# Mamba stage: ScalarE copies the first spare bank between the two halves of the next unit's decays

## The reference, cut to the stage that is changed

A decoder of two layers on x (8 batches x 100 tokens x 128) with a context of 8 x 1444 x 128. Its first operation is a bidirectional Mamba block; the second is a cross attention whose keys and values come from the context.

## Time and profile before

| | |
|---|---|
| median of 3 runs | 1030.12 us (1027.02 to 1030.46) |
| profiled execution | 1027.33 us, its span 1025.5 us |
| busy PE / DVE / ACT / POOL | 91% / 68% / 58% / 40% |
| decays, L448 ACT, x128 | 74.4 us, 593 ns each; idle before them 33.4 us |
| weighings, L703 DVE, x64 | 61.7 us, 964 ns each; idle before them 2.8 us |
| additions to y, L313 PE, x256 | 96.3 us |

### The profile page before, as it was taken

One profiled execution on the slowest core, in us unless ns is written; L12 is line 12 of the kernel. 1 busy time (PEld: TensorE's weight loads), 2 busy tenths in 40 slices (PEclk: granted clock), 3 DMA queues, 4 the chain that ended last, 5 costly groups with the idle time before them and its releaser, 6 DMA issues.

```text
span 1025.5 us, 16449 instructions
## 1 busy us (share of the span) xinstructions
PE 934.7 (91%) x5558; PEld 556.4 (54%) x5558; DVE 692.4 (68%) x1083; ACT 589.8 (58%) x1165; POOL 411.5 (40%) x263
## 2 busy tenths in 40 slices
PE   6789999997799999999887978999999999998776
PEld 3345555552255555555444535776776777765444
DVE  3799889986977887775036626857857857842352
ACT  3577868764477777778745754454454454443354
POOL 3697657643101111100010110775775775764000
PEclk9899999996699999999998995999999999999998
DMA  2467687847365544541030002110100110000000
GB/s 68 156 232 271 221 275 233 311 158 221 78 193 134 141 110 117 133 101 46 2 99 1 1 1 61 57 30 32 55 29 32 55 29 7 23 1 0 1 1 17
DMA packets 54006, 95.67 MB, mean 93 GB/s; under 512 B 12001, under 2 KB 36481, under 8 KB 53810
## 3 DMA queue, kind: packets, MB, share of 16 engines
q1 hardware_dynamic: 48002, 71.79, 24.2%
q10 hardware_dynamic: 5936, 23.00, 6.2%
HBM read 78.01 MB, written 16.68 MB: 92 GB/s over the span
## 4 chain that ended last, share of the span: by engine, by line
PE 60%; DVE 7%; ACT 6%; issue 4%; POOL 2%; DMA 1%; POOLq 0%; ACTq 0%; DVEq 0%
PE ps L1469 11%; PE ps L1492 10%; PE ps L871 8%; PE ps L898 7%; PE ps L840 6%; PE ps L1436 4%; PE ps L931 3%; DVE arena L1016 2%; PE ps L1238 2%; ACT arena L1335 2%; PE ps L1449 2%; POOL arena L1581 1%; PE ps L1510 1%; DVE arena L1284 1%; PE ps L880 1%
## 5 line engine op out<-in xcount | busy, mean ns | idle before, releaser
L1581 POOL TENSOR_TENSOR arena<-arena 128x800 f32<-128x800 f32 x96 | 184.8, 1925 | 113.2 <-ACT arena L1553 112.4
L957 ACT ACTIVATE arena<-ps 128x400 f32<-128x400 f32 (+1 forms) x384 | 167.2, 503 | 60.0 <-PE ps L898 57.1
L996 DVE TENSOR_REDUCE arena<-ps 128x1 f32<-128x512 f32 (+3 forms) x273 | 162.2, 652 | 39.5 <-PE ps L840 36.4
L1553 ACT ACTIVATE arena<-arena 128x400 f32<-128x400 f32 x192 | 101.0, 536 | 133.6 <-DVE arena L1615 133.4
L1615 DVE TENSOR_TENSOR arena<-ps,arena 128x400 f32<-128x400 f32 x192 | 106.4, 568 | 88.5 <-PE ps L1492 88.5
L1469 PE MATMUL ps<-arena 128*128 128x400 f32 (+1 forms) x384 | 150.6, 501 | 0.4 <-issue 0.4
L582 POOL TENSOR_TENSOR arena<-arena 128x800 f32<-128x800 f32 x63 | 118.2, 1893 | 37.8 <-DVE arena L692 20.0
L840 PE MATMUL ps<-arena 128*128 128x512 bf16 (+3 forms) x312 | 122.6, 403 | 7.2 <-DVE arena L969 3.2
L692 DVE TENSOR_TENSOR_SCAN arena<-ps,arena 128x400 f32<-128x400 f32 x128 | 119.6, 977 | 11.6 <-ACT ps L448 5.1
L898 PE MATMUL ps<-arena 97*128 97x200 bf16 (+1 forms) x768 | 116.9, 251 | 0.0
L313 PE MATMUL ps<-arena,weights_mamba 128*128 128x400 f32 x256 | 96.3, 499 | 0.0
(11 more groups left out here) (211 smaller groups left out, 1332.8 us busy)
## 6 DMA issues: line engine op xcount, KB each, us to landing
arena<-b_rows SPq DMA_DIRECT2D x64, 400.0 KB, 4.2
arena<-k_parts SPq DMA_DIRECT2D x48, 192.0 KB, 4.0
k_parts<-arena ACTq DMA_DIRECT2D x8, 1083.0 KB, 6.9
arena<-k_parts SPq DMA_DIRECT2D x48, 169.0 KB, 3.5
v_rows<-arena ACTq DMA_DIRECT2D x8, 816.0 KB, 10.8
arena<-v_rows SPq DMA_DIRECT2D x8, 816.0 KB, 6.5
ctxT<-ctx_t ACTq DMA_DIRECT2D x8, 722.0 KB, 9.6
ctxT<-ctx_t SPq DMA_DIRECT2D x8, 722.0 KB, 4.2
```

Source lines behind the costliest of these rows:

```text
L957: nc.scalar.activation(PT[kt % 2][0:n, g * HT:(g + 1) * HT], PS[0:n, QK_BANKS[g], 0:HT], ACT.Exp).then_inc(exp_done, 1)
L996: nc.vector.tensor_reduce(MX[0:m, t, c:c + 1], PS[0:m, max_bank(unit), 0:KC[c][1]], X_AXIS, ALU.max).then_inc(mx_read, 1)
L1581: nc.gpsimd.tensor_tensor(DS[0:n, :], PT5[kt % 2][0:n, :], (ZERO if kt == 0 else DS)[0:n, :], ALU.add).then_inc(ds5, 1)
```

```diff
             for s in range(UNITS1):
-                if s + 1 < UNITS1:
-                    for j in range(2):
+                for j in range(2):
+                    if s + 1 < UNITS1:
                         decay(s + 1, j)
-                for j in range(2):
                     contexts(s, j)
                 side_users(s)
                 act_transfers(s)
```

## The result

| | before | after |
|---|---|---|
| median of 11 runs | 1028.76 us (1023.08 to 1030.89) | 1034.12 us (1029.78 to 1041.04) |
| ratio | | 1.0056, 95% interval 1.0033 to 1.0080 |
| profiled execution, span | 1027.33 us, 1025.5 us | 1034.03 us, 1032.2 us |
| first VectorE instruction behind the Mamba stage (L147) starts at | 233.5 us | 239.4 us |

The kernel became slower by 0.56%, 5.4 us by the medians. (The change removes one line, so L692 of before is L691, L703 is L702.)

The account below looks back on a forecast made before the run. VectorE was taken to pace the Mamba stage at 2.84 us per unit. Long fills cost 12 us, more where TensorE lags (2 us at one unit), less an unsized allowance for TensorE catching up: 10 us net, 1040 us, range 1031 to 1052.

Parts of the forecast that it names:

- What paces the stage: Mamba stage: VectorE sets the pace, two scans of about 0.94 us and one weighing of 0.96 us, 2.84 us per unit.
- No loss in a plain unit: Units with a short L356 fill: second decay ready near 134.0 us, its scan due at 134.16 us, 0.2 us to spare.
- Long fills, 8 batches x 3 turns x 0.5 us = 12 us: Bank 0 fills in three turns of seven take 0.6 to 0.8 us longer, so scans come 0.4 to 0.6 us late.
- Where TensorE lags it is worse: Copy L513 at 149.01 us would delay the decay behind it; scan ends near 151.3 us, weighing began at 149.35: 2 us lost.
- The rival, 1026 us by a better use of the gap between the decays: Copies fill ScalarE's 0.3 us wait between decays; most of 5.1 us returns. No own chance; within 0.5% 0.14, faster beyond 0.06.
- an allowance: Whole stage: stalled VectorE lets TensorE catch up, and some weighings waited for TensorE anyway; unsized, total taken as 10 us net.

## Why the prediction was right, and where its sum was off

The stage runs in 64 units. In each VectorE makes a pair of scans, each fed by one decay of ScalarE, and one weighing (the product with C); TensorE fills the spare banks in turns 0 to 6, over and over. A long fill of bank 0 is a float32 key product (turns 0 and 3) or the eight value matmuls (turn 6); the other turns have one short matmul.

**The main cause, shown.** ScalarE's second decay was put behind a copy that has to wait for TensorE to fill spare bank 0, and where that fill ends late the decay reaches VectorE, which paces the stage, too late. With the new order in the turns with a short fill only, the kernel took 1026.63 us against 1028.95 us (ratio 0.9974, interval 0.9957 to 0.9991) and its stage grew by 0.3 us, beside 1.7 us behind one slow DMA issue of that execution; with it in the turns with a long fill only, it took 1035.12 us (ratio 1.0046, interval 1.0030 to 1.0063) and the stage grew by 6.1 us, as with the full change (6.0). With the full change and the value fill moved ahead of TensorE's additions, it took 1031.13 us where the changed kernel took 1034.12 us, and its stage grew by 2.7 us instead of 6.0.

**What paces the stage: right.** VectorE needs 2.84 us per unit, two scans and a weighing, and the unbroken units kept exactly that in both traces. The changed kernel lost its 6.0 us in steps, nearly all at units where a scan waited for a decay: 11.0 us of such waits against 5.1 before.

**No loss in a plain unit: right.** The forecast left 0.2 us to spare behind a short fill; in the trace of the changed kernel the second decay ended at 136.32 us and its scan was due at 136.49 us. With the new order in these turns alone, 31 units, the stage grew by 0.3 us. One of them stepped by 0.9 us, the one where TensorE comes late from the eight skip matmuls, and two units on 0.8 us of that were regained.

**Long fills, 8 batches x 3 turns x 0.5 us = 12 us: the step that failed, in size and in count.** Six of the 24 fills lie in two stretches (units 22 to 27 and 34 to 41) where TensorE also projects dt for a later part of the scan. The other 18, 9 us by the forecast, cost 4.0 us, and only nine of them cost anything.
- Turn 6, the eight value matmuls: 0.44 to 0.68 us at five places, close to the forecast (0.4 to 0.6). The last of the eight batches has no decay left to delay.
- Turn 3, a float32 key product: 0.28 us at three places and not 0.4 to 0.6. In the one looked at, the fill ended at 94.18 us and the scan fed by it began at 95.43 us: 1.25 us for copy, decay and handovers, where the forecast had counted some 1.4 to 1.5 us. The decay starts before the copy ahead of it has ended (copy 94.22 us and 0.69 us long, decay at 94.81 us), so there is one handover less. The Trainium skill says the same in "ScalarE: Activation LUTs", section "What ACT_TABLE_LOAD costs": back-to-back activations overlap by about 93 ns; here it is 0.10 us. Behind the value copy of turn 6 there is no overlap: in the program ScalarE waits for the end of that copy before it reports the bank free, the decay began 0.20 us behind the copy's end, and from the end of the fill (82.33 us) to the scan (83.79 us) it took 1.46 us, as long as the forecast had counted.
- Three more turns 3 outside the stretches cost nothing, since there VectorE came later by itself: in the changed kernel it waited 0.27 us for GpSimd's input window at one, and it had an operation of 0.98 us more and a memset of 0.13 us ahead of the scans at the others.
- Turn 0, as long a fill: 0.28 us the first time, when no turn 6 had gone before, and then nothing at five places. There it follows turn 6, whose stall holds back VectorE's second scan but not TensorE's next fill, so it comes with slack. When the values were filled earlier and turn 6 no longer stalled, turn 0 showed 0.27 to 0.29 us in all five places. Stalls of one chain in neighbouring units are not added up; the first pays for the second.

**"Where TensorE lags it is worse", 2 us lost at one unit: right in mechanism, too large once the account is closed.** At the two units where a value fill also stood behind a dt projection on TensorE, the weighing came 1.74 and 1.01 us later. But the kernel before had waits of its own there (1.04, 0.88, 1.35 and 0.77 us for decays, 1.22 and 0.67 us for the broadcast of C), and the changed kernel gave much of its delay back within a few units: 1.10 us and 1.08 us net for the two stretches. One step of 0.88 us in the second came with a short fill, which was late behind eight other matmuls of TensorE (those that add the skip term). The waits of the new trace by themselves mislead here: five of over 1 us make 8.0 of the 11.0 us, and the stretches that hold them lost 2.2 us, because several stand where there was a wait before.

**The rival, 1026 us by a better use of the gap between the decays: not seen with the full change.** The prediction's other way was that the copies would use up time in which ScalarE idles and most of 5.1 us of waits would go. In the plain turns ScalarE's copy waited about 0.5 us for TensorE in that gap, so nothing was won there in the trace. The kernel with the new order in short turns only did run 2.3 us faster than before, near this rival's 1026 us; but the one execution traced was the slowest of the twelve and shows no shorter stage, so whether that is this effect is open.

**Why an order on one engine can do this.** ScalarE issued the second decay only after the copy, though the decay's own inputs were there (at a turn 6, the decay could have begun at about 82.0 us, when the first decay was done and its inputs were ready, and it began at 83.17 us). The Trainium skill, "PSUM — Partial Sum Buffer", section "Engine vs sequencer instructions", states it as a rule: the queues of ScalarE, VectorE and GpSimd are strictly first in, first out. By that rule a wait for a slow producer is inherited by all that stands behind it, and the trace agrees in the turn just named: 1.17 us, of which the copy itself is 0.60 us.

The net forecast was 1040 us, +10; measured were 1034.12 us, +5.4. It lies in the range, and the direction came out; the term of the long fills was over twice too much. The step from 12 us and some 2 us more down to 10 us net was an allowance that no sum stood behind; that it went the right way was in part luck.

## What to carry to other kernels

Before work is slipped into a gap of an engine, look at when its input is ready and not only at how long it takes: 0.6 us of copying fitted into the slack, the wait in front of it did not. Put work that waits for a late producer behind whatever feeds the engine that sets the pace, or move the producer forward first. And price such an edit by the differences of a regular event from unit to unit (here the weighings), since a long wait in the new trace may only replace one of the old.

## What the runs showed of the hardware beside that

Issuing a DMA can hold its engine: one context load issued by ScalarE took 2.59 us where the same load took 0.50 us the other five times of that trace, and as ScalarE also makes the decays, VectorE lost 1.78 us behind it. Between 60 and 240 us of the six traces ScalarE's issues took 0.3 to 0.7 us each, but for this one and one of 1.79 us in the changed kernel with the values filled earlier; so a single profiled execution can carry a step of 1.7 us that has nothing to do with the edit.
